# Three of eight shared-expert units behind the routed experts, and layer 1's weights turned at the end of layer 0's attention

**Profile.** How to read it: one execution, slowest core, us unless ns; L and a number is a source line. 1 busy time by engine, 2 the same in 40 slices (tenths; PEclk the granted TensorE clock), 3 DMA queues, 4 the chain that set the end, 5 groups by cost and what they waited for, 6 DMA issues and landing times.

```text
span 1039.3 us, 23407 instructions
## 1 busy us (share of the span) xinstructions
PE 962.0 (93%) x6926; PEld 752.5 (72%) x6927; DVE 555.2 (53%) x1418; ACT 568.9 (55%) x2254; POOL 444.3 (43%) x823
## 2 busy tenths in 40 slices
PE   6999998898899899999999999989769999999995
PEld 5788777555777577777777777754558888888884
DVE  3778897673454488888777888967001100111111
ACT  5778777301222378677778788761224443544442
POOL 4433336540331657677455333385143223243232
PEclk9999999898999899999999999999889999999998
DMA  7522131161575211111003200023364224342321
GB/s 221 169 72 71 59 115 51 57 229 60 178 231 188 62 37 42 38 40 31 2 2 116 80 10 15 14 93 119 88 195 116 39 31 95 71 118 44 111 41 26
DMA packets 70198, 87.70 MB, mean 84 GB/s; under 512 B 12804, under 2 KB 61132, under 8 KB 70124
## 3 DMA queue, kind: packets, MB, share of 16 engines
q0 software_dynamic: 17744, 41.20, 14.7%
q1 hardware_dynamic: 44064, 37.67, 12.2%
q10 hardware_dynamic: 8316, 7.91, 2.4%
HBM read 51.39 MB, written 36.66 MB: 85 GB/s over the span
## 4 chain that ended last, share of the span: by engine, by line
PE 68%; DVE 9%; ACT 7%; issue 6%; POOL 6%; DMA 4%; POOLq 0%; ACTq 0%; DVEq 0%; SPq 0%
PE bank L1918 12%; PE bank L1927 11%; PE bank L1628 6%; PE bank L1642 6%; ACT Pr L865 5%; PE bank L1672 4%; PE bank L1605 4%; PE bank L1613 4%; PE bank L1656 3%; POOL xg_d L712 3%; PE bank L1598 2%; PE bank L1872 2%; PE bank L1852 2%; PE bank L1833 2%; PE bank L1876 2%
## 5 line engine op out<-in xcount | busy, mean ns | idle before, releaser
L865 ACT ACTIVATE Pr<-bank,negm 128x128 f32<-128x128 f32 x768 | 274.6, 385 | 44.5 <-DVE negm L1053 40.2
L865 ACT ACTIVATION_READ_ACCUMULATOR Pr<-bank,negm 128x1 f32 x768 | 171.5, 223 | 0.0
L1918 PE MATMUL bank<-room,w 128*128 128x256 f32 (+1 forms) x672 | 156.2, 361 | 13.2 <-issue 10.0
L1539 DVE TENSOR_TENSOR room<-bank,b_cur 128x512 f32<-128x512 f32 x21 | 14.5, 692 | 262.9 <-PE bank L1927 242.7
L1918 PEld LDWEIGHTS bank<-room,w 128*128 128x128 f32 x672 | 122.4, 194 | 31.5 <-issue 11.6
L1053 DVE TENSOR_REDUCE negm<-bank 128x4 f32<-128x512 f32 x192 | 131.0, 684 | 26.3 <-PE bank L1628 12.2
L1060 DVE COPY PT<-bank 128x512 f32<-128x512 f32 x192 | 130.3, 679 | 15.8 <-PE bank L1642 7.8
L1642 PE MATMUL bank<-ident,Pr 128*128 128x128 f32 x768 | 114.9, 278 | 11.0 <-ACT Pr L865 10.9
L1628 PE MATMUL bank<-room,Qt 32*128 32x256 f32 x768 | 108.8, 400 | 2.6 <-DVE PT L1060 2.5
L570 POOL TENSOR_TENSOR note<-eps 128x1 f32<-128x1 f32 x92 | 20.0, 218 | 212.8 <-DVE room L1544 148.1
L1642 PEld LDWEIGHTS bank<-ident,Pr 128*128 128x128 f32 x768 | 89.3, 142 | 29.4 <-ACT Pr L865 17.2
(11 more groups left out here) (275 smaller groups left out, 1806.4 us busy)
## 6 DMA issues: line engine op xcount, KB each, us to landing
w<-in_L_ffn_e_w POOLq DMA_DIRECT2D x16, 1024.0 KB, 7.8
yg_d<-zeros SPq DMA_DIRECT2D x32, 256.0 KB, 2.5
XL<-xg_d SPq DMA_DIRECT2D x23, 256.0 KB, 3.7
room<-xg_d SPq DMA_DIRECT2D x22, 265.0 KB, 2.8
yg_d<-XL ACTq DMA_DIRECT2D x22, 256.0 KB, 3.7
ctx<-in_ctx SPq DMA_DIRECT2D x32, 128.0 KB, 2.1
xg_d<-zeros SPq DMA_DIRECT2D x8, 265.0 KB, 4.9
xg_d<-zeros SPq DMA_DIRECT2D x8, 256.0 KB, 3.9
```

The source lines that it names most:

```text
L865: i = act.activation(Pr[g % 2][:, j, :], ps_S[g][:, P * j:P * j + P], ACT.Exp, bias=negm[g][:, j:j + 1], accum_out=sums[p][:, h:h + 1])
L1918: m = pe.matmul(ps_h[f % 4][:, 0:n], w1[p][:, c, P * f:P * f + P], xgT[:, c, 0:n], start=(c == 0), stop=(c == DC - 1))
```

**Starting point.**

- time, median of 3: 1036.45 us
- profiled execution: 1040.94 us, span 1039.3 us
- TensorE matmul busy: 962.0 us (93%)
- ScalarE, VectorE, GpSimd busy: 568.9, 555.2, 444.3 us
- mean granted TensorE clock: 0.970 of full speed
- chain that ended last, share by engine: PE 68%, DVE 9%, ACT 7%, issue 6%, POOL 6%, DMA 4%

**Reference program.**

```python
# 16 sequences x 128 tokens, D = 256; every attention has 16 heads
x = x + attn0(layernorm(x), ctx)            # q @ wq.T + b, k, v, softmax, @ wo.T
h = layernorm(x)
shared = silu(h @ Sg) * (h @ Su) @ Sd       # Sg, Su: 256 x 256
top2 = top_k(softmax(h @ Wr), 2)            # 16 experts, hidden width 128
routed = sum(weight_e * (silu(h @ Wg[e]) * (h @ Wu[e]) @ Wd[e]) for e in top2)
x = x + routed + shared
x = x + attn1(layernorm(x), ctx)            # again weights used transposed
x = x + block(layernorm(x))                 # causal attention, 8 experts, top 2
```

**Modification.** Units 5, 6 and 7 of the shared expert are issued after the last routed block, in place of 48 filler matmuls. The weights of the shared expert's second half move from a buffer of routed set 1 to a part of XL that is free then, so that routed expert 1's weights load without a wait and expert 0's load after four units. The weights with the indexes 4 to 6 are transposed in the end of attention 0 in place of filler, into other PSUM banks, and weight 7 there ahead of the ranking of the tiles 8 to 11 and the choices that follow. The last unit's second output goes to bank 7, and its addition stands behind the normalising of the first tile of attention 1.

```diff
-        set0 = [sb(f"set{i}", [P, 3, D]) for i in range(SH)] + [w[:, 0:3, :] for w in w2]
+        set0 = [sb(f"set{i}", [P, 3, D]) for i in range(SH)] + [w[:, 0:3, :] for w in w2] + [XL[:, 8:11, :]]
+        def shared_out(u, i):
+            return banks[7] if u == U0 - 1 and i == 1 else ps_y0[i]
+        UA = U0 - 3
+        RAW_HOME = ((4, 5), (5, 2), (6, 3))
+        S_SETS = [0, SETS]
 # gpsimd
             def routed_weights():
-                for e in range(SH):
-                    pool.wait_ge(s_y, TG * (e + 1))
-                    load_routed(pool, e, e)
+                load_routed(pool, 1, 1)
+                pool.wait_ge(s_y, TG)
+                load_routed(pool, 0, 0)
 # scalar, in attention 0's end
                         if i == 0:
                             reciprocals_out(t0 + NB - 1, 1)
+                            if layer == 0:
+                                for k, home in RAW_HOME:
+                                    weight_out(k, home)
             attention(0)
-            for i in range(4, len(raw_names)):
-                weight_out(i)
+            weight_out(7, 5)
             route_exp(0, 2)
...
             store_outputs(last, 1)
+            for u in range(UA, U0):
+                shared_gate(u)
 # vector
                     normalise(x, t0 + b, b, b)
+                    if layer == 1 and b == 0:
+                        add_shared(U0 - 1)
...
-            for u in range(U0):
+            for u in range(UA):
                 hidden(u)
                 if u:
                     add_shared(u - 1)
...
             block_output(last, 1, last >> 1)
+            hidden(UA)
+            hidden(UA + 1)
+            add_shared(UA)
+            hidden(UA + 2)
+            add_shared(UA + 1)
             attention(1)
 # tensor, finish()
                 weigh_values(t, 1, 1)
-                keep_busy(ps_A, 14)
+                if layer == 0:
+                    pe.wait_ge(s_raw1, 64)
+                    for i, home in RAW_HOME:
+                        turn_weight(i, home)
                 turn_last(phase, 1, t)
...
                 for i in range(2, 4):
+                    if layer == 0:
+                        pe.wait_ge(s_wTe, 4 + i)
                     turn_last(phase, i, t)
-                    keep_busy(ps_A, 2)
                     logits(phase, NB - 4 + i, i % 2, ps_FL[i])
+                if layer == 0:
+                    pe.wait_ge(s_wTe, 5)
+                    turn_weight(7, 5)
                 rank(phase, 1)
...
-            for i in range(4, len(raw_names)):
-                turn_weight(i)
...
-            for u in range(U0):
+            for u in range(UA):
                 gate_up(u)
...
-            down0(SETS - 1, last_block(pe, 0))
-            keep_busy(ps_B, 48)
+            last = last_block(pe, 0)
+            down0(SETS - 1, last)
+            gate_up(UA)
+            gate_up(UA + 1)
+            pe.wait_ge(s_yo[0], last + 2)
+            for u in range(UA, U0):
+                down(u)
+                if u + 2 < U0:
+                    gate_up(u + 2)
+            pe.wait_ge(s_acc, U0 - 1)
             attention(1)
```

More of the change, by code:

```diff
@@ L280, in build @@
         s_clear = sem("s_clear")
-        s_wS = [sem(f"s_wS{i}") for i in range(2)]
+        s_wS = {i: sem(f"s_wS{i}") for i in (0, SETS)}
         s_wA = [sem(f"s_wA{i}") for i in range(SETS)]
@@ L469, in _ @@
                 cols = slice(F0 * p, F0 * p + F0)
-                load0(sp, s_wS, p, a["L0_ffn_Sg"][:, cols], a["L0_ffn_Su"][:, cols], a["L0_ffn_Sd"][cols, :])
+                load0(sp, s_wS, S_SETS[p], a["L0_ffn_Sg"][:, cols], a["L0_ffn_Su"][:, cols], a["L0_ffn_Sd"][cols, :])
             def first_row(phase, k):
@@ L801, in _, with weight_out @@
             act.dma_start(vec_rows[ROW_E:NROW, :], a["L1_ffn_e_b1"].rearrange("e (c p) -> (e c) p", p=P)).then_inc(s_rows, 16)
-            def weight_out(i):
+            def weight_out(i, home=None):
                 act.wait_ge(s_wT, i + 1)
@@ L808, in weight_out @@
                         j = act.copy(w[:, c, :].rearrange("p (k g r) -> p g k r", k=DC, g=NG),
-                                     banks[i % 8][:, D * c:D * c + D].rearrange("p (g k r) -> p g k r", k=DC, g=NG))
+                                     banks[i if home is None else home][:, D * c:D * c + D].rearrange("p (g k r) -> p g k r", k=DC, g=NG))
                     j.then_inc(s_wTe, 1)
                 else:
-                    act.copy(w[:, :, :].rearrange("p c n -> p (c n)"), banks[i % 8][:, :]).then_inc(s_wTe, 1)
+                    act.copy(w[:, :, :].rearrange("p c n -> p (c n)"), banks[i if home is None else home][:, :]).then_inc(s_wTe, 1)
             for i in range(2):
@@ L946, in attention, with shared_gate @@
                             reciprocals_out(t0 + NB - 1, 1)
+                            if layer == 0:
+                                for k, home in RAW_HOME:
+                                    weight_out(k, home)
             attention(0)
-            for i in range(4, len(raw_names)):
-                weight_out(i)
+            weight_out(7, 5)
             route_exp(0, 2)
-            for u in range(U0):
+            def shared_gate(u):
                 act.wait_ge(s_gu, u + 1)
@@ L1455, in add_shared @@
                     j = dve.tensor_tensor(X[:, b:b + 2, :].rearrange("p b d -> p (b d)"), X[:, b:b + 2, :].rearrange("p b d -> p (b d)"),
-                                          ps_y0[i][:, :], ALU.add)
+                                          shared_out(u, i)[:, :], ALU.add)
                 j.then_inc(s_acc, 1)
-            for u in range(U0):
+            for u in range(UA):
                 hidden(u)
@@ L1471, in _ @@
                     assert steps[0] == RT[1][0], steps
-            add_shared(U0 - 1)
+            add_shared(UA - 1)
             dve.wait_ge(s_tab[0], 1)
-            dve.wait_ge(s_acc, U0)
+            dve.wait_ge(s_acc, UA)
             for i, free in enumerate((s_bmul, s_bhid, s_yo[0], s_xc, s_xc)):
@@ L1563, in _, with turn_weight @@
             pe.wait_ge(s_const, 5)
-            def turn_weight(i):
+            def turn_weight(i, home=None):
                 for c in range(DC):
                     for o in range(DC):
-                        j = pe.transpose(banks[i][:, D * c + P * o:D * c + P * o + P], raw[i][:, o, P * c:P * c + P], ident[:, :])
+                        j = pe.transpose(banks[i if home is None else home][:, D * c + P * o:D * c + P * o + P], raw[i][:, o, P * c:P * c + P], ident[:, :])
                 j.then_inc(s_wT, 1)
@@ L1777, in attention @@
                         pe.wait_ge(s_wTe, 3)
+                    else:
+                        pe.wait_ge(s_acc, U0)
                     values(layer, t0, 0, t0)
@@ L1810, in finish @@
                 for i in range(2, 4):
+                    if layer == 0:
+                        pe.wait_ge(s_wTe, 4 + i)
                     turn_last(phase, i, t)
-                    keep_busy(ps_A, 2)
                     logits(phase, NB - 4 + i, i % 2, ps_FL[i])
+                if layer == 0:
+                    pe.wait_ge(s_wTe, 5)
+                    turn_weight(7, 5)
                 rank(phase, 1)
             attention(0)
-            pe.wait_ge(s_raw1, 64)
             pe.wait_ge(s_res, NB)
@@ L1820, in _ @@
             pe.wait_ge(s_rt, RT[0][1] + CHOICE[0] + 1)
-            for i in range(4, len(raw_names)):
-                turn_weight(i)
             def gate_up(u):
                 p, g = u // TG, u % TG
-                pe.wait_ge(s_wS[p], 48)
+                pe.wait_ge(s_wS[S_SETS[p]], 48)
                 wait(pe, s_silu, u - 1)
@@ L1830, in gate_up @@
                 cols = slice(GT * P * g, GT * P * g + GT * P)
-                for w, ps in ((wg[p], ps_g), (wu[p], ps_u)):
+                for w, ps in ((wg[S_SETS[p]], ps_g), (wu[S_SETS[p]], ps_u)):
                     for c in range(DC):
@@ L1839, in down @@
                 for i in range(GT):
-                    j = pe.matmul(ps_y0[i // 2][:, D * (i % 2):D * (i % 2) + D], hid[u % 2][:, P * i:P * i + P], wd[u // TG][:, :],
+                    j = pe.matmul(shared_out(u, i // 2)[:, D * (i % 2):D * (i % 2) + D], hid[u % 2][:, P * i:P * i + P],
+                                  wd[S_SETS[u // TG]][:, :],
                                   start=True, stop=True)
@@ L1863, in _ @@
                     down(u - 1)
-            down(U0 - 1)
-            pe.wait_ge(s_acc, U0)
+            down(UA - 1)
+            pe.wait_ge(s_acc, UA)
             def gate_up0(p, k):
```

**Effect.** Faster: a run takes 1.2% less time than it did.

The changed kernel takes 1023.84 us, the median of 4 runs (1021.67 to 1026.04); the kernel before 1035.59 us (4 runs, 1034.61 to 1041.3). The ratio is 0.9879 with a 95% interval of 0.9839 to 0.9919: 1.2% faster, about 12 us.

What follows compares the result with a forecast made beforehand. TensorE was taken to set the pace until the last routed block, then a wait for data. About 18 us won ahead of the blocks less 6.6 behind them gave about 11 us: 1025 us, range 1018 to 1032.

Steps and rivals of the forecast that it cites:

- Three units less ahead of the blocks: In front of the routed blocks, three shared units of 3.43 + 1.73 us each are taken out, 15.5 us in all.
- The new wait in front of attention 1: From last block to layer 1's first transposition, the longer chain takes 18.3 us, 6.6 more than the 11.7 before.
- The choice of experts for the last tokens: Ahead of the blocks, its exponential, held by ScalarE's copies of turned weights, starts about 200.8 instead of 202.60, winning 1.8 us.
- About 1 us less at VectorE's additions: Ahead of the routed blocks, some 1 us less is spent at VectorE's additions, helping the blocks start about 18 us earlier.
- A microsecond back in the first steps of attention 1: At layer 1's start the gathers are all there, which may give a microsecond back to its first steps.
- The way to the other side: Dropped filler and a longer wait leave TensorE at lower clock; five remaining units take twice 5.16 us, losing 26: about 1051.

**Why the prediction was right.**

The forecast was 1025 us, 11 us faster, and 1023.84 was measured. The main cause of the gain is that three shared units no longer stand ahead of the routed blocks: they took 3 x 5.16 = 15.5 us there, and give back 6.65 us in front of attention 1. With the units moved alone, and the weights turned where they were before, the kernel took 1026.16 us, 0.9895 of the kernel before (0.9860 to 0.9930), which is nearly the whole gain of 0.9879 (0.9839 to 0.9919).

The fairest pair of traces are two executions whose first two blocks had the same granted clock, near 0.53: 1039.3 us of span before and 1028.5 changed. Their difference of 10.8 us divides so:

| stretch | before | changed | difference |
|---|---|---|---|
| start to the first routed block | 253.75 | 235.63 | -18.1 |
| the blocks | 82.44 | 82.13 | -0.3 |
| last block to attention 1 | 11.66 | 18.31 | +6.65 |
| attention 1 to the end | 691.45 | 692.43 | +1.0 |

The 18.1 us are the three units (15.5), 0.8 us of an earlier second unit, and 1.8 us behind it, nearly all of which is TensorE's clock. The forecast had 15.5, 1.8 for the earlier choice and 1 for VectorE's additions, 18.3 in all. The large term and the total came out as forecast; the two small ones did not, and that their sum fits is luck.

- **Three units less ahead of the blocks, 15.5 us.** Right. From the start of the second unit to the first block the change takes the time from 45.90 to between 28.5 and 28.6 us in the four traces of kernels with three units taken away there, and to 33.80 with two.
- **The new wait in front of attention 1, 18.3 instead of 11.7 us.** Right: 18.31 us in each of the three traces with three units, 13.15 with two, 11.61 with the units left out. The path is TensorE up to the second unit's down matmuls, its addition on VectorE, and then the sum over the gathered rows. No wait for the gather is left on it.
- **The choice of experts for the last tokens 1.8 us earlier, because the weights of layer 1 are turned earlier and ScalarE no longer copies them ahead of the exponential.** The mechanism came, with a smaller size. The exponential starts right after its input, but that input is 1.2 and 1.4 us later in the two traces of the changed kernel, not 0.9, and the second unit starts 1.5 and 0.8 us earlier. In the second of them the first unit, slowed by the lower clock, held the choice's matmuls back as well. That the moved turning shortens the kernel was not shown: alone it took 1037.10 us, a ratio of 1.0002 (0.9975 to 1.0028). An effect of 2 us fits into that interval, as none does.
- **About 1 us less at VectorE's additions.** This step failed. TensorE waits for VectorE twice as before, 1.81 and 1.47 us against 1.96 and 1.47. Neither wait goes away with the moved units: the first stands behind VectorE's table of the blocks (with three operations of about 1.24 us each, from 220.83 in the changed kernel), the second ahead of the down matmuls of whichever unit is the last one there. What was won in its place, 1.7 us, is TensorE's clock: a down and a gate-up group that took 2.48 and 4.82 us in the kernel before, at a mean granted clock of 0.76, run at 2.4 GHz in all the kernels with a change (1.97 us for the down group, 3.60 for the gate-up group where it still stands there). The level fell there in both traces of the kernel before and in none of the six others; why is not shown.
- **A microsecond back in the first steps of attention 1, since the gathered rows are there.** Not borne out. From the first to the second tile's transposition it is 5.73 and 4.37 us in the two traces of the kernel before, and 4.39 and 5.68 in the two of the changed one: it varies with the execution, not with the change.
- **The way to the other side, TensorE at the lower clock for want of filler, for all five remaining units.** It came for the first unit alone and cost little. That unit took 5.78 and 6.33 us in the changed kernel (granted clock 0.68 and 0.62), and 4.15 before. The choice it would have waited for anyway hid the loss in the first trace and all but some 0.5 us in the second. From the second unit on the clock was full (1.00 from 206.4 to 227.2).

The Trainium skill, "TensorE: Matmul & The Clock Gate", Part 1, names two clock states of the engine, 1.2 and 2.4 GHz. It also says that the number of slow matmuls at the start of one kernel varies from run to run. The traces agree on two levels, and show the variation in the middle of this kernel: the same block matmuls took 2.08 us at a mean granted clock of 0.52 and 1.13 us at 1.00, in two executions of the changed kernel.

**What to carry to other kernels.**

Work that can be put behind a stage is free only as far as the wait there is long, and the room is measured from the last instruction ahead of it to the first behind it, with the consumer's own chain (here addition, moments, normalising) added to the moved work. Here the room of 11.7 us was filled by about two units, which cost 1.5 us there, and the third saved 5.2 us in one place to cost 5.2 us in the other. What is taken away in front pays only while TensorE is the one that is waited for: in the changed kernel VectorE's table of the blocks already holds up the down matmuls of the last unit but one by 1.81 us. Whether a fourth moved unit would still save its 5.2 us was not tried. Before a difference of a few microseconds between two traces is explained, compare the granted clock of the stretch in both, and take a second trace of the same kernel. An ablation that changes values may change the amount of work where later stages route by them.

**What the runs showed of the hardware.**

- After the same idle gaps of 1.47 and 2.21 us ahead of the first block, the first two blocks of the routed experts ran at a mean granted clock of 1.00 in one execution of the changed kernel and of 0.52 in another; they took 6.4 and 10.4 us. That is 4 us of a kernel of 1024, a third of the gain that was to be measured, and it differs between executions of one and the same kernel. In the two traces of the kernel before the lower level came both times (a mean of 0.53 for the first 11.0 and 7.3 us), so it isn't shown that it comes equally often in both kernels. The 10.8 us of the pair of like clock don't hang on this.
- With the turning of the weights moved alone, attention 1 began 3.1 us earlier than in the repeated trace of the kernel before, and the end came 1.1 us later, with identical code behind. That stretch took 692.9 us against 688.7, while two executions of the kernel before differ by 2.8 us in it and two of the changed kernel by 3.4. Its mean granted clock was 0.97 against 0.98, but it was 0.97 in the shortest of the changed kernel's too (689.0 us), so the cause of the difference stays open.
